# The z2 stage of a graph network: one more chunk of eight split into fp16 parts, by GpSimd and VectorE together

**Trace summary.** How to read it: one execution, slowest core, us unless ns; L and a number is a source line. 1 busy time by engine, 2 the same in 40 slices (tenths; PEclk the granted TensorE clock), 3 DMA queues, 4 the chain that set the end, 5 groups by cost and what they waited for, 6 DMA issues and landing times.

```text
span 783.4 us, 15460 instructions
## 1 busy us (share of the span) xinstructions
PE 751.3 (96%) x5092; PEld 522.3 (67%) x5092; DVE 714.3 (91%) x1663; ACT 611.4 (78%) x1221; POOL 90.5 (12%) x111
## 2 busy tenths in 40 slices
PE   8999999999999999999999999999999898999874
PEld 6677777777677767776777677767766475444542
DVE  5888989899999999999999999999999999788898
ACT  4778687878787887787887878787868686599597
POOL 0000100000000000000000000000000100168462
PEclk9999999999999999999999999999999999999998
DMA  6000010100101010101010101010000011044356
GB/s 206 27 28 28 0 48 36 45 37 28 55 29 55 27 54 27 54 27 54 27 54 27 54 27 54 27 55 24 31 28 28 1 36 47 28 160 163 108 190 240
DMA packets 17694, 44.46 MB, mean 57 GB/s; under 512 B 2032, under 2 KB 3184, under 8 KB 17520
## 3 DMA queue, kind: packets, MB, share of 16 engines
q1 hardware_dynamic: 17504, 43.81, 15.6%
q10 hardware_dynamic: 144, 0.07, 0.0%
HBM read 27.09 MB, written 16.78 MB: 56 GB/s over the span
## 4 chain that ended last, share of the span: by engine, by line
PE 83%; DVE 12%; DMA 2%; ACT 1%; POOL 1%; issue 0%; DVEq 0%; SPq 0%
PE gate_bank L872 15%; PE gate_bank L873 15%; PE gate_bank L887 6%; PE gate_bank L897 6%; PE gate_bank L949 5%; PE front_bank L776 3%; PE front_bank L793 3%; PE front_bank L787 3%; PE front_bank L781 3%; PE gate_bank L880 3%; PE gate_bank L856 3%; PE gate_bank L857 2%; PE gate_bank L858 2%; DVE gate_i L1473 2%; PE back_bank L836 2%; PE back_bank L838 2%
## 5 line engine op out<-in xcount | busy, mean ns | idle before, releaser
L872 PE MATMUL gate_bank<-h_hi,w_hi 128*128 128x256 f16 (+2 forms) x528 | 162.0, 307 | 3.0 <-ACT gate_o L1043 1.3
L873 PE MATMUL gate_bank<-h_hi,w_lo 128*128 128x256 f16 (+2 forms) x528 | 161.7, 306 | 0.0
L1043 ACT ACTIVATE gate_i<-gate_bank,lstm_bias 128x512 f32<-128x512 f32 (+2 forms) x176 | 100.1, 569 | 35.9 <-PE gate_bank L897 22.6
L1043 ACT ACTIVATE gate_o<-gate_bank,lstm_bias 128x512 f32<-128x512 f32 (+2 forms) x176 | 99.8, 568 | 22.3 <-PE gate_bank L897 17.5
L887 PE MATMUL gate_bank<-h_lo,w_hi 128*128 128x256 f16 (+2 forms) x384 | 115.8, 301 | 0.0
L872 PE MATMUL gate_bank<-s_hi,w_hi 128*128 128x256 f16 (+2 forms) x384 | 112.6, 302 | 2.4 <-DVE s_hi L1320 2.2
L873 PE MATMUL gate_bank<-s_hi,w_lo 128*128 128x256 f16 (+2 forms) x384 | 112.5, 301 | 0.0
L1049 ACT ACTIVATE gate_f<-cell 128x512 f32<-128x512 f32 (+2 forms) x176 | 89.6, 511 | 26.2 <-DVE cell L1303 13.5
L1306 DVE SCALAR_TENSOR_TENSOR gate_f<-gate_o,gate_f 128x512 f32<-128x512 f32 (+2 forms) x176 | 93.9, 537 | 13.6 <-ACT gate_f L1049 12.8
L1043 ACT ACTIVATE gate_g<-gate_bank,lstm_bias 128x512 f32<-128x512 f32 (+2 forms) x176 | 99.8, 567 | 3.6 <-PE gate_bank L858 2.4
L897 PE MATMUL gate_bank<-s_lo,w_hi 128*128 128x256 f16 (+2 forms) x384 | 101.9, 302 | 0.0
(11 more groups left out here) (276 smaller groups left out, 1771.7 us busy)
## 6 DMA issues: line engine op xcount, KB each, us to landing
x_kept<-normed_parts SPq DMA_DIRECT2D x16, 512.0 KB, 2.6
z<-x_kept SPq DMA_DIRECT2D x16, 512.0 KB, 3.8
rows_sb<-in_x SPq DMA_DIRECT2D x15, 512.0 KB, 3.3
x_front<-in_x SPq DMA_DIRECT2D x15, 512.0 KB, 4.4
out<-z SPq DMA_DIRECT2D x15, 512.0 KB, 3.1
z<-in_wr SPq DMA_DIRECT2D x1, 1536.0 KB, 6.8
x_front<-in_x SPq DMA_DIRECT2D x2, 256.0 KB, 3.1
out<-z SPq DMA_DIRECT2D x2, 256.0 KB, 2.8
```

What stands on the lines that cost most here:

```text
L872: mm(dst, w[0], v[0], start=start, stop=False)
L873: mm(dst, w[1], v[0], start=False, stop=False)
L1043: ins = activation(acts[gate][h][:, 0:n], gate_bank[h][bank_of(job, gate)][:, 0:n], ACT.Tanh if gate == "g" else ACT.Sigmoid, bias=lstm_bi ...
```

**Starting point.**

| | us |
|---|---|
| median of three runs (787.11 to 788.22) | 787.16 |
| the profiled execution | 785.19 |
| its span | 783.4 |
| z2 stage on TensorE, first L949 to the last turn's end | about 681.3 to 732 |
| in 705.50 to 717.50: PE busy | 12.00 |
| in 705.50 to 717.50: DVE busy | 10.62 |
| in 705.50 to 717.50: ACT busy | 12.00 |
| in 705.50 to 717.50: POOL busy | 10.87 |

**Task.**

```
agg = jnp.einsum('nm,bmd->bnd', A_hat, features)
x = agg.reshape(-1, d)
h = jax.nn.relu(_batchnorm(x @ W1.T + b1, g1, be1))
out = h @ W2.T + b2
out = _batchnorm(out, g2, be2)
```

**Modification.** From the second turn on chunk 4 is split as well. GpSimd casts its halves, after the parts of chunk 2; VectorE subtracts them, after it has stored chunk 1 of the turn. The parts lie in `h0T`. The order of the ReLUs moves chunk 4 ahead of chunk 6 and 3. VectorE's loops over quarters are written out.

```diff
-        FIRST_RELUS, RELU_ORDER = (0, 1, 2, 3, 4, 7, 5, 6), (2, 0, 1, 6, 3, 4, 7, 5)
+        FIRST_RELUS, RELU_ORDER = (0, 1, 2, 3, 4, 7, 5, 6), (2, 0, 1, 4, 6, 3, 7, 5)
+        SHARED = 4
...
+        shared_parts = h0T[:].bitcast(F16)
...
+                    if c and k == 0:
+                        pool.wait_ge(r_ready, c * (2 * TURN) + (2 * relus.index(SHARED) + 2))
+                        if c > 1:
+                            pool.wait_ge(z2_full[SHARED % 4], (c - 1) * (TURN // 4) + (SHARED // 4 + 1))
+                        for j in range(2):
+                            nc.gpsimd.tensor_copy(shared_parts[:, j, 0:BANK], z[:, c * TURN + SHARED, j, :]
+                                                  ).then_inc(shared_high, 1)
...
-                    if m in split:
-                        parts = r_parts[SPLIT.index(m)]
-                        pe.wait_ge(r_split, split_parts(c, split.index(m), 1))
+                    shared = m == SHARED and not (isinstance(c, int) and c == 0)
+                    if m in split or shared:
+                        parts = shared_parts if shared else r_parts[SPLIT.index(m)]
+                        if shared:
+                            pe.wait_ge(shared_low, 2 * c)
+                        else:
+                            pe.wait_ge(r_split, split_parts(c, split.index(m), 1))
...
-            with dve.Fori(0, QUARTERS // 2) as c:
+            for q in range(QUARTERS):
                 for m in range(4):
-                    z2_stats(c, m)
-                    keep_z2(c, m)
...
+                    if (q, m) == (QUARTERS - 1, 3):
+                        continue
+                    stats = z2_stats(q, m)
+                    if m == 0 and q in (QUARTERS // 2, QUARTERS - 1):
+                        stats.then_inc(z2_early, 1)
+                    keep_z2(q, m)
+                    if (q, m) == (QUARTERS // 2, 0):
+                        early_z2(0, CHUNKS // 2, 0)
+                    if (q, m) == (QUARTERS - 1, 0):
+                        early_z2(CHUNKS // 2, CHUNKS - 4, 1)
+                    if q and q % 2 == 0 and m == 1:
+                        for j in range(2):
+                            dve.wait_ge(shared_high, q - 1 + j)
+                            ve.tensor_tensor(shared_parts[:, j, BANK:2 * BANK], z[:, 4 * q + SHARED, j, :],
+                                             shared_parts[:, j, 0:BANK], ALU.subtract).then_inc(shared_low, 1)
```

More of the change, by code:

```diff
@@ L448, in gnn_lstm_kernel @@
         r_split = sem("r_split")
+        shared_high = sem("shared_high")
+        shared_low = sem("shared_low")
         r_high = sem("r_high")
```

**Estimate beforehand.** TensorE sets the z2 stage's pace, VectorE its end; TensorE's 1.29 us saving is lost to GpSimd's lateness and two subtractions, net 0.0 to +0.1 us before small loop savings. Predicted 787.1 us, range 786.3 to 788.2.

**Effect.** New time over old: 1.0073, so slower.

The changed kernel took 790.92 us, the median of seven runs (790.03 to 798.92); the kernel before took 787.11 us beside it (785.76 to 788.22). The ratio is 1.0073, 95% interval [1.005, 1.0096]: slower by 3.8 us or about 0.7%.

What follows compares the result with a forecast made beforehand.

Steps and rivals of the forecast that it cites:

- a subtraction cost VectorE 0.60 us: VectorE, z2 stage: each added subtraction 0.60 us long by a similar one, 0.54 without the overlap.
- TensorE save 0.43 us a turn: TensorE, z2 stage: a split chunk replaces an fp32 one in three turns, shedding 0.43 us each, 1.29 in all.
- the first changed turn lose its gain: First changed turn: GpSimd finishes chunk 7's parts at about 705.7 us, TensorE could start at 705.24; gain nearly gone.
- the two last subtractions eat what was left of the gain: Last turn, VectorE: two subtractions eat its 0.43 us and the others' remaining gain; net 0.0 to +0.1 us.
- the statistics of chunk 28: Last turn, VectorE: they start at 728.06 us against 728.01 before, though TensorE would have the chunk ready near 727.2.
- VectorE's statistics of chunk 25: Last turn, VectorE: they started at 723.53 us before and now come at about 723.2.
- Its way to slower: z2 stage: subtractions longer beside GpSimd's traffic, TensorE waiting for chunk 4; about 788.5 us, chance of slower 0.13.

**Why the prediction was wrong.**

The main cause of the measured 3.8 us: VectorE's six new subtractions read both inputs from SBUF while GpSimd works through its own casts and subtractions from SBUF, and VectorE is held up by it, with TensorE waiting behind. With the first input of the subtraction taken from an idle PSUM bank instead, everything else as in the change, the kernel took 786.3 us where the changed kernel took 791.0 and the kernel before 786.2; each subtraction then lasted 0.68 us, where the changed kernel's trace had them between 0.68 and 8.49. With both inputs in SBUF again but GpSimd made to wait until they were done, each lasted 0.68 us too.

Point by point:

- The prediction had a subtraction cost VectorE 0.60 us, 0.54 without the overlap of two records. This is the step that failed: it took the price from where GpSimd was almost idle and put nothing for a collision. The 0.60 came from the LSTM part, where GpSimd was busy for 28 of 643 us (20 to 663 us, kernel before); in the turn from 705.50 to 717.50 us it was busy for 10.87 of 12.00. In the changed kernel's profiled execution the chain held 13.45 us of subtractions where 3.6 to 4.1 were due. There is a small misreading beside it: the 0.60 is a mean over three widths, and the 128x512 subtraction by itself took 0.69 us there. Without the collision it took 0.68 us in this stage, 0.60 from start to start instead of the 0.54.
- It had TensorE save 0.43 us a turn, 1.29 us in all. As a price that held: an fp32 chunk took 1.72 us and a split one 1.29. With the collision removed by the PSUM input, the turns of TensorE took 12.37, 12.20 and 12.05 us instead of 12.47 (from its first matmul of chunk 7, at 694.60, 706.97, 719.17 and 731.22 us): 0.1, 0.27 and 0.42 us. In the second of these turns TensorE still waited some 0.16 us for VectorE's subtractions of chunk 4, which the prediction did not have there.
- It had the first changed turn lose its gain because GpSimd delivers chunk 7 late. That mostly named the wrong waiter. In the run with the PSUM input GpSimd finished chunk 7 at 706.81 us, about when the prediction said (12.21 us after TensorE's first matmul of the previous chunk 7; 12.28 predicted), and TensorE's matmuls went from chunk 6 to 7 at 706.97 us without a gap. What TensorE had waited for was the ReLU of chunk 3, which the new order puts one chunk later: with that order and the loop alone the turn took 12.79 us instead of 12.47. The prediction also read the start of chunk 7 before as 705.67 us, which is the last matmul of chunk 6; chunk 7 started at 705.89. By an estimate from these rows (694.60 + 12.47 - 0.43 = 706.64 against 706.81), GpSimd would have held TensorE up by about 0.2 us had the ReLU not done so. That nearly all of one turn's gain would go was right, by another wait.
- It had the two last subtractions eat what was left of the gain, so that the sum is about zero. That held for the kernel without the collision: 1.0001 of the kernel before, interval [0.9991, 1.0012]. There the statistics of chunk 28 started 729.08 - 694.60 = 34.48 us after TensorE's first matmul of chunk 7 in the first turn; before it was 728.01 - 693.42 = 34.59, and the prediction had 34.64. Part of the agreement is luck, as two misses partly offset each other. VectorE's statistics of chunk 25 came 0.28 us earlier than predicted: they started 0.20 us after TensorE began the next chunk, where it had been 0.44 before, and 0.21 with the order and the written-out loop alone. The two subtractions then took 1.20 us instead of 1.08. With the subtractions left out altogether the kernel was faster, 784.7 us, ratio 0.9983 [0.9972, 0.9995].
- Its way to slower, subtractions that are longer beside GpSimd's traffic with TensorE waiting for chunk 4, at 788.5 us, was the right mechanism, put at too low a price and, with slower at 0.13, at a low chance. It gave no working for a size, and a wait of the size found is not in it: one subtraction took 8.49 us, until GpSimd ran dry at 722.45 us, and ended 0.55 us later.

A part of the traced loss is a follow-up: after TensorE had stood for 7.82 us, its granted clock was 0.57 on average for the next 5 us, and its matmuls took 2.1 us more.

Open is why the profiled executions lose about 13 us and the others 3 to 6. Two profiled executions, on two occasions, had the same long subtraction, 8.49 and 8.47 us, and took 798.92 and 799.99 us; of the others none took over 793.06 us. That the others have shorter stretches of the same wait fits their times, and with the PSUM input their loss is gone too, but there is no trace of one. TensorE's granted clock over the whole execution points the same way for the longest of them: 0.992 in those of 792.51 and 793.06 us, 0.989 and 0.987 in the two profiled ones, and 0.993 or more in 32 executions of the kernel before. Open as well is the rule by which one engine is let in before the other: in the same trace GpSimd lost time as well, as one pair of its subtractions took 3.16 us instead of 2.27.

**What to carry to other kernels.**

Before work is divided between VectorE and GpSimd, ask of each VectorE instruction how many inputs it reads from SBUF: one that reads two, beside a GpSimd that hardly ever pauses, has no price that can be taken from a stretch in which GpSimd idles. Look for the same instruction where both engines are busy, in the same width: a row of the profile's page can be a mean over several. Where the data can lie in PSUM, take one input from there, which here brought the six back to 0.68 us each (in a probe: the real input lies in SBUF). Making the two take turns is no cure when GpSimd has little time to spare: with it the kernel took 6.7 us more than the kernel before, where the collision cost 3.8 to 4.8.

**What the runs showed of the hardware that was not expected.**

- VectorE's held-up instruction was not let in when GpSimd's running instruction ended. It waited through the rest of one pair of subtractions and two further rounds of casts and subtractions, 8.49 us in all, and finished 0.55 us after GpSimd's last one.
- GpSimd showed next to nothing of that wait: its rows beside it are 2.27 and 1.17 us, as they are elsewhere. In the turn before, though, two of its subtractions took 3.16 us together.
- The same subtraction took 0.68 us with its first input in PSUM and 0.68 with both in SBUF and GpSimd idle; so here the second read from SBUF cost nothing by itself.
